# Expert tiles of a mixture-of-experts layer: where VectorE signals and where it drains

**Trace summary.** How to read it: one execution, slowest core, us unless ns; L and a number is a source line. 1 busy time by engine, 2 the same in 40 slices (tenths; PEclk the granted TensorE clock), 3 DMA queues, 4 the chain that set the end, 5 groups by cost and what they waited for, 6 DMA issues and landing times.

```text
span 1841.7 us, 43030 instructions
## 1 busy us (share of the span) xinstructions
PE 1595.2 (87%) x10623; PEld 1332.2 (72%) x10624; DVE 1280.5 (70%) x3679; ACT 1149.7 (62%) x3802; POOL 952.5 (52%) x1774
## 2 busy tenths in 40 slices
PE   4999999999999959999999997699999973019887
PEld 2999999999999946777767776477777752018776
DVE  6788888888888766777677777478888857005443
ACT  0666666666666655777777773099999970005554
POOL 2455555555555523555555550156776750756555
PEclk8999999999999978999999999799999995559999
DMA  8700001000000100000000000000000002113330
GB/s 223 91 0 0 0 0 46 0 0 0 0 0 5 29 1 1 1 1 0 0 0 0 0 1 1 1 7 18 11 11 17 12 19 93 48 28 51 50 44 17
DMA packets 53988, 37.90 MB, mean 21 GB/s; under 512 B 10642, under 2 KB 49712, under 8 KB 53704
## 3 DMA queue, kind: packets, MB, share of 16 engines
q1 hardware_dynamic: 41656, 30.99, 7.3%
q0 software_dynamic: 12272, 6.22, 2.5%
HBM read 22.00 MB, written 17.86 MB: 22 GB/s over the span
## 4 chain that ended last, share of the span: by engine, by line
PE 63%; DVE 11%; issue 9%; DVEq 6%; ACT 5%; POOL 3%; POOLq 3%; DMA 1%; SPq 1%; ACTq 0%
PE bank L285 19%; PE bank L1794 6%; PE bank L1614 6%; PE bank L1590 6%; PE bank L1582 6%; PE bank L1814 3%; PE bank L1622 3%; ACT bank L1453 3%; DVE parts L1163 3%; POOL sorted_x L714 2%; PE bank L1806 2%; DVEq L1349 2%; PE bank L1800 1%; POOLq L315 1%; DVE bank L1195 1%
## 5 line engine op out<-in xcount | busy, mean ns | idle before, releaser
L285 PE MATMUL bank<-parts 128*128 128x512 f32 x2304 | 599.5, 406 | 18.2 <-DVE parts L1163 4.1
L285 PEld LDWEIGHTS bank<-parts 128*128 128x128 f32 x2304 | 417.7, 190 | 145.0 <-DVE parts L1163 61.4
L628 POOL TENSOR_TENSOR parts<-arena,parts 128x512 fp32r<-128x512 f32 x128 | 164.5, 1285 | 196.7 <-ACT parts L1446 196.7
L1387 ACT ACTIVATE arena<-bank,small 128x128 f32<-128x128 f32 x512 | 179.9, 377 | 82.7 <-DVE small L1074 82.7
L1453 ACT ACTIVATE bank<-bank,vecT 128x512 f32<-128x512 f32 x256 | 169.5, 662 | 97.3 <-PE bank L285 96.0
L1496 ACT ACTIVATE arena<-bank,small 128x128 f32<-128x128 f32 x512 | 179.5, 386 | 1.0 <-DVE small L1293 1.0
L726 POOL DMA_INDIRECT out<-arena x71 | 109.5, 1542 | 82.0 <-DVE arena L1365 78.8
L1394 ACT ACTIVATE arena<-bank 128x512 f32<-128x512 f32 x128 | 76.5, 597 | 111.6 <-PE bank L285 106.8
L1195 DVE TENSOR_TENSOR bank<-bank,arena 128x512 f32<-128x512 f32 x128 | 89.3, 697 | 81.2 <-ACT bank L1453 81.2
L1549 ACT ACTIVATE arena<-bank,arena 128x128 f32<-128x128 f32 x284 | 81.1, 368 | 83.9 <-PE bank L1851 83.9
L1794 PE MATMUL bank<-arena 64*128 64x256 f32 x512 | 129.1, 407 | 1.1 <-ACT arena L1496 1.0
(11 more groups left out here) (368 smaller groups left out, 3567.9 us busy)
## 6 DMA issues: line engine op xcount, KB each, us to landing
sorted_x<-empty SPq DMA_DIRECT2D x1, 4579.5 KB, 47.4
arena<-sorted_x SPq DMA_DIRECT2D x71, 64.5 KB, 1.8
out<-big SPq DMA_DIRECT2D x16, 256.0 KB, 2.3
wide<-ids_rows SPq DMA_DIRECT2D x3, 896.0 KB, 11.2
big<-in_L_ffn_w SPq DMA_DIRECT2D x1, 2048.0 KB, 9.5
con<-in_constants SPq DMA_DIRECT2D x1, 1681.5 KB, 7.0
out<-arena POOLq DMA_INDIRECT x71
sorted_x<-wide,arena POOLq DMA_INDIRECT x64, 2.3
```

What stands on the lines that cost most here:

```text
L285: last = eng.matmul(dst, lhs[a], rhs[b], start=start and k == 0, stop=stop and k == 2)
L628: pool.tensor_tensor(hid_lo[:, c % 4], hid[:, (c // 2) % 2], hid_hi[:, c % 4].bitcast(F32), ALU.subtract).then_inc(lo_even, 1)
L1387: last = act.activation(prob[:, c, :], C[h][:, k * P:k * P + P], ACT.Exp, bias=negm[:, c:c + 1], scale=SCALE, accum_out=rsum[:, c:c + 1])
```

**Starting point.**

| what | value |
|---|---|
| time, median of 2 runs | 1845.57 us (1844.79 to 1846.36) |
| the profiled execution's own time | 1843.51 us |
| span of that execution | 1841.7 us |
| busy, PE / DVE / ACT / POOL | 87% / 70% / 62% / 52% of the span |
| expert tiles, first to last matmul | about 1648 to 1830 us of the span |
| granted TensorE clock in the loop, 1678.9 to 1810 us | 1.00 |
| copies of L1351 / L1352 / L1353, mean | 449 / 337 / 371 ns, 70 of each |
| addition L1359 / token numbers L1365, mean | 292 / 154 ns, 71 of each |

**Reference program.**

```python
h2 = _layernorm(x, ln2_g, ln2_b)
probs = jax.nn.softmax(xf @ router_w + router_b, axis=-1)
_, topk_idx = jax.lax.top_k(probs, TOP_K)
out = jnp.zeros_like(xf)
for i in range(N_EXPERTS):
    mask = (topk_idx == i).any(-1)
    ...
    xi = xf[jnp.minimum(sel, T - 1)]
    hi = jax.nn.gelu(xi @ w1[i] + b1[i], approximate=False)
    yi = hi @ w2[i] + b2[i]
    out = out.at[sel].set(yi, mode='drop')
return x + moe_out.reshape(B, S, D)
```

**Patch.** The drain behind the three copies and the drain behind the addition go; their signals move onto the last copy and onto the addition. A drain without a signal comes in ahead of the register load at the head of the step.

```diff
             def tile(i, k):
                 t = 4 * i + k
                 if ontile(t + 1):
                     m = (k + 1) % 4
+                    dve.drain()
                     e = dve.value_load(table_i[0:1, at(t + 1)], min_val=0, max_val=MOE_E - 1)
                     wait(dve, f_g, t - 2)
                     dve.tensor_copy(tile_w1[:, m, :].unsqueeze(1), w1[:, at(e), :])
                     dve.tensor_copy(tile_b1[:, m, :], b1[:, at(e * MOE_C, MOE_C)])
-                    dve.tensor_copy(tile_b2[:, m, :].unsqueeze(1), b2[:, at(e), :])
-                    dve.drain().then_inc(f_w, 1)
+                    dve.tensor_copy(tile_b2[:, m, :].unsqueeze(1), b2[:, at(e), :]).then_inc(f_w, 1)
                 if ontile(t - 1):
                     n = (k - 1) % 4
                     wait(dve, f_out[n], 16 * (i + (k - 1) // 4))
                     wait(dve, f_d, t)
-                    dve.tensor_tensor(tile_y[:, n, :], C[(k - 1) % 2][:, 0:P], tile_b2[:, n, :], ALU.add)
-                    dve.drain().then_inc(f_y, 1)
+                    dve.tensor_tensor(tile_y[:, n, :], C[(k - 1) % 2][:, 0:P], tile_b2[:, n, :], ALU.add).then_inc(f_y, 1)
```

**Outcome.** The edit saved 1.1% of the run time.

| kernel | median | ratio to before, 95% interval |
|---|---|---|
| before | 1845.57 us (1844.79 to 1846.36, 2 runs) | |
| changed | 1825.53 us (1824.53 to 1826.53, 2 runs) | 0.9893 (0.9869 to 0.9917) |

The change takes 20.0 us off the kernel, 1.1%. The profiled executions took 1843.51 and 1826.53 us. From the first expert copy to the end of the span it is 192.8 us before (1648.86 to 1841.7) and 173.6 us after (1651.09 to 1824.7), so the gain lies in the expert tiles. The granted TensorE clock between 1680 and 1790 us is 1.00 in both and explains none of it.

A forecast was written before the change was run, and what follows sets the result against it. VectorE was taken to set the pace before, a ring with TensorE to cap the saving at 0.37 us a tile; 0.32 us for 60 looped tiles, 19 us, plus about 1 us outside gives 1826 us, range 1815 to 1838.

The forecast's parts named there:

- The new drain at the head: Ahead of the register load: the load starts only once the token copy has ended, giving back an estimated 0.1 us.
- VectorE set the pace before: Expert-tile loop before the change: the chain of waits stays on VectorE's queue, 2.615 us for a tile.
- The removed drains: Behind copies and addition in VectorE's step: nearly all of the idle 0.21 + 0.19 = 0.40 us leaves the step.
- The 0.52 us that were feared of it: Slower case: head drain costs 0.52 us, none hidden, against 0.40 saved; 1854 us; chance 0.01 slower by over 2%.
- VectorE alone: VectorE's queue in the loop after the change, without TensorE's limit: about 2.3 us a tile.
- A ring through both engines: Copies, TensorE matmuls, next step's addition, token copy, load, later copies: about 4.5 us for two tiles, 2.25 us each.
- a gain of over 2%: Would want over 0.6 us a tile, a step below TensorE's own 2.15 us; chance 0.03.

**Why the prediction held, and where its sizes were off.**

The main cause of the 20.0 us is that two drains left a queue that set the pace of the loop. A tile went from 2.616 to 2.279 us, and 60 looped tiles make 20.2 us of that. With the copies' drain alone put back into the changed kernel it took 1841.9 us, with the addition's drain alone put back 1836.7 us, against 1825.5 with neither: both removals are needed, and each is worth more than ten microseconds beside the other. The new drain at the head of the step takes part of it back: with it and both old drains the kernel took 1855.5 us, so the two removals are worth 30 us and the new drain costs 10.

- VectorE set the pace before: held. Lengthening its step alone, with a third drain at its head, lengthened the kernel from 1845.2 to 1855.5 us.
- The removed drains were put at 0.40 us a step, the idle time behind copies and addition. This term was too small. With the addition's drain put back and the copies' drain gone, the gap ahead of the addition fell from 0.224 to -0.084 us; with the copies' drain put back and the addition's gone, the gap ahead of the token copy fell from 0.241 to -0.081. Together that is 0.63 us, since the instructions don't only close up but start before the one in front has ended.
- The new drain at the head was put at 0.1 us, an estimate that no row of the trace gave. This term was too small as well: in the kernel before it lengthened the stretch between token copy and next copies from 0.866 to 1.032 us, in the changed kernel it is 1.053. The 0.52 us that were feared of it, and that would have made the kernel slower, were far off.
- VectorE alone was put at 2.3 us a tile after the change. It is about 2.0: the measured 2.279 less the 12.0 us that the addition waited for TensorE in 48 steps.
- A ring through both engines (copies, two groups of matmuls, addition, token copy, register load, copies two steps on) was put at 2.25 us a tile and was to set the limit: held. The chain of waits after the change goes round that way in 4.5 to 4.6 us for two tiles, and when the copies were made one tile earlier, so that they no longer fed TensorE's next step, the same queue ran at 2.167 us a tile and the kernel took 1815.7 us. That the sum of the ring came so near owes something to luck. In one turn of 4.48 us (from 1739.94 us) TensorE's two groups took 2.16 us, as forecast from 2.15, but the stretch from the addition's start to the end of the token copy took 0.36 us in place of 0.49, the way from there to the copies 0.96 in place of 0.85, the copies 0.91 in place of 0.8, and the two hand-overs between the engines 0.09 in all in place of 0.2: errors of about 0.1 us that cancel.

So two terms of VectorE's sum missed, and the total came out at 1825.5 us against a forecast of 1826 because the ring, not that sum, set the pace. The extra saving in the queue became waiting for TensorE. The forecast total also holds 0.32 us of saving for a tile where the ring left room for 0.37; 0.337 were measured.

The prediction left out a second ring, which lies close behind: the token copy waits for the output DMA of the tile four back, whose buffer it needs. Taking away the head drain too left the time at 1825.6 us, and there 39% of the chain that ended last is this DMA; with the copies made a tile earlier it is 52%. So the 1815.7 us are not what VectorE's queue alone would allow.

One term was missing altogether. VectorE's copies take 0.63 us by themselves and 0.845 in the kernel before, because they stand while GpSimd's indirect DMA instruction is at some point of its 1.54 us. Leaving that DMA out brought them to 0.633 us. The runs fit that it depends on the phase of the two engines how often they meet: before, all 43 groups of copies counted were stretched, after, 27 of 49. The change shortened them to 0.771 us on average, while with the copies' drain put back they took 0.942, which is 0.17 of the 0.30 us a tile that this drain cost.

The forecast said that a gain of over 2% would want over 0.6 us a tile, a pace of about 2.0 us, below TensorE's own 2.15. The runs fit that: the fastest kernel with all the work in it ran at 2.167 us a tile and gained 1.6%, and TensorE was busy there for 108.5 of 110 us.

**What to carry to other kernels.**

Price a drain by what the next instruction could have overlapped, not only by the idle time behind it: here 0.31 to 0.34 us each against 0.2 us of visible gap, and a drain at the head of a step cost 0.17 us. Before summing such savings, follow the ring that a consumer's answer closes over several steps, because it caps them; making the producer run one tile further ahead took this cap away and brought half as much again, until the next ring, through the output buffers, set in at 2.17 us a tile. A change of an engine's phase can also bring it into or out of collision with another engine, so compare the durations of instructions that the change didn't touch.

**What the runs showed of the hardware.**

VectorE's copies were held by GpSimd's indirect DMA instruction, but not for all of it. In the changed kernel one group of copies began 0.06 us after that instruction's start (1740.89 against 1740.83 us), took 0.64 us, and ended 0.70 us after it. Stretched groups ended 1.08 us or 1.56 us after its start, the latter just behind its end (1.54 us), and took up to 1.07 us where the copies' drain had been put back.

The Trainium skill says of this, on the page "SBUF — State Buffer", section "Who interferes with whom", that VectorE's copies in a two-port mode and GpSimd share a pair of ports, and that whoever issues first holds it for the whole instruction while the other is blocked. The traces agree that the copies stand, and that they don't once the GpSimd instruction is gone (0.633 us); they don't agree on the whole instruction, since copies begun 0.06 us into it took no longer than without it (0.64 us), and here the measurement decides.
